# Half of the squares on ScalarE, the statistics of x1 spread out, and two interleaved output groups in an 8-core spectral block

## The chip, the cores and the metric

The kernel runs on all 8 cores of one Trainium2 chip. Its time is the device time of the slowest core in microseconds (us). TensorE multiplies matrices; VectorE, ScalarE and GpSimd work element by element; SyncE (SP) issues the DMA transfers. Each engine runs its own instruction list in order, and engines wait for one another through semaphores.

## What is computed

Sixteen images of 32 x 32 pixels and 384 channels pass two residual layers. `_gn` is a group normalisation over 32 groups of channels.

```
# layer 0
h = relu(gn(x) @ w_pw1) ** 2                    # 384 -> 768 channels; this is also `bias`
f = rfft2(h, axes=(1, 2), norm='ortho')         # 32 x 17 complex, 8 blocks of 96 channels
o1 = relu(complex_matmul(f, w1) + b1)           # per block 96 -> 96
o2 = softshrink(complex_matmul(o1, w2) + b2, 0.01)
x1 = x + (irfft2(o2) + bias) @ w_pw2            # 768 -> 384 channels
# layer 1
c   = conv1x1(gn(x1))                           # 384 -> 16 channels
g   = softmax of the best two of 4 gates, from c averaged over the pixels
out = x1 + conv1x1(sum_i g_i * resize_down(conv3x3(resize_up(c, 2**i))))
```

## The kernel before

Each core makes six passes, b = 0 to 5, one image each: four images that only serve the gates and two of its own. The passes overlap: in pass b, for b > 0 (`tail` in the code), the second half of image b-1 is done beside the first half of image b. What sets the order of work is written out by hand: every engine has a function `iteration(b)` that names its steps in order, and every step waits for counts of semaphores. No planner or scheduler stands behind it.

The steps of a pass, with the engine and the line:

- *pw1* (TensorE, L590 to L592): 16 row tiles n = 0 to 15 of the hidden tensor `hid`, each 128 pixels x 384 channels; n = 0 to 7 are the first half of the channels, n = 8 to 15 the second. Each product of two float32 is made of three matmuls on a high and a low part.
- *relu* (ScalarE, L968) empties the bank of a tile into `hid`, and *square* (GpSimd, L1576) squares it in place. `fold_rows` (VectorE, L1126 and L1128) then makes sum and difference of two neighbouring tiles; it stands at every odd n.
- *transform* (TensorE, L619): twelve groups (tile, parity) a pass of the Fourier transform, 8 matmuls each, all into the same pair of banks, `col_bank`. `fold_copy` (ScalarE, L985) copies one of the two banks, `fold` (VectorE, L1136 and L1138) adds and subtracts the other; its second instruction frees the pair for the next group. `fold_even` (VectorE) and `fold_odd` (GpSimd), L472 to L476, then finish the spectrum of a group. The groups of the first three tiles stand beside tiles n = 8 to 15 of pw1, those of the last three in the units u = 0 to 5.
- *units* u = 0 to 8: the block matmuls. Layer 1 (TensorE, L639, L649), `hidden` (ScalarE, L998 and L1000: a relu, and its high part), `hidden_lo` (GpSimd, L1591: its low part), layer 2 (TensorE, L669 to L682), and `shrunk` (VectorE, L1161 and L1165), four of them a unit, two units later; `shrunk` empties the banks of layer 2.
- `real_columns` (VectorE), `mixed_hi` (ScalarE, L1011) and `mixed_lo` (GpSimd, L1598) prepare the spectrum for *pw2* (TensorE, L702 to L704), which has eight output groups i and six parts k; `mix_lo` has one tile for each k. In each pass the first two groups, i = 4 and 5, and of them the parts k = 0 to 2, stand in unit u = 8 ahead of the last layer 2. `columns` (TensorE, L751) and, a pass later, L791 finish the inverse transform.
- *the statistics of x1* for the second normalisation: `bn_x1` (VectorE, L1203), six instructions a pass, and `aggregate` (L1217), for the image of the pass before, whose x1 is made by `residual` (L1198). The same line L1203 makes the statistics of the next image at the end of a pass.

Of the kernel before, what the change touches and what calls it, by code (L numbers as in the profile page):

```python
# [17 lines left out]
NT = TOK // P  # L18
# [158 lines left out]
def build(nc, x, w_pw1, star, mlp1_in, mlp2_in, w_pw2, c1w, c1b, clw, clb, c2, gate_w, gate_b, tables, stencils, out, at):  # L177
    with ExitStack() as ctx:
# [144 lines left out]
        pw1_ps, relu_sb, square_sb = sem("pw1_ps"), sem("relu_sb"), sem("square_sb")  # L323
# [137 lines left out]
        OUTPUTS = [(j, k, half) for j in range(OWN) for half in range(2) for k in range(KC)]  # L461

# [106 lines left out]
        def _(pe):  # L569
# [141 lines left out]

            def pw2_first(b, j):

                if j == 0:
                    pe.wait_ge(mid_sb, 3 * UNITS * (b + 1))
                    if b == 0:
                        pe.wait_ge(w_pw2_sb, 2 * HT)
                if j == 2 and b == NI - 1:
                    pe.wait_ge(taps_sb, TAPS)
                if j >= 2:  # L720
                    pe.wait_ge(soft_sb, 4 * UNITS * b + 4 * (UNITS - 1) + j - 2)
                pw2_half(b, FIRST_ORDER[j], 0)
# [22 lines left out]
            def columns(b, j):  # L745

                i = OUT_ORDER[j]
                pe.wait_ge(pw2_sb, NP2 * b + max(j + 1, 5))
                if j >= 4:
                    pe.wait_ge(cols_sb, NP2 * b + j - 3)  # L750
                mm(tail_bank[j % 4][:, 0:C], table("col_inv0" if i == 0 else "col_inv"), spectrum_out[i],  # L751
                   start=True, stop=True).then_inc(cols_ps, 1)
# [111 lines left out]
            def iteration(b):  # L864
# [25 lines left out]
                for u in range(UNITS + 1):  # L890
# [12 lines left out]
                    for j in range(2) if last else ():  # L903
                        pw2_first(b, j)
# [56 lines left out]
        def _(act):  # L961
            fn = nc.scalar.activation

            def relu(b, n):
                m, t = divmod(n, NT)
                act.wait_ge(pw1_ps, 2 * NT * b + n + 1)
                source = bank[n] if b == 0 and n < NT else front_bank[n % 2]
                fn(hid_m[m][:, t, :], source[:, 0:HM], ACT.Relu).then_inc(relu_sb, 1)  # L968

# [147 lines left out]
        def _(dve):  # L1117
            v = nc.vector

            def fold_rows(b, n):  # L1120

                m, t = divmod(n, NT)
                upper, lower = hid_m[m][:, t - 1, :], hid_m[m][:, t, :]
                done = NT * b + n // 2 + 1
                dve.wait_ge(square_sb, 2 * done)
                v.tensor_tensor(lower, upper, lower, ALU.add).then_inc(sum_sb, 1)  # L1126
                dve.wait_ge(sum_sb, done)
                v.scalar_tensor_tensor(upper, upper, 2.0, lower, ALU.mult, ALU.subtract).then_inc(hid_ready, 1)  # L1128
# [279 lines left out]
            def iteration(b):  # L1408
# [11 lines left out]
                for n in range(NT, 2 * NT):  # L1420
# [10 lines left out]
                    if tail and n == 2 * NT - 2:  # L1431
                        bn_x1(b - 1, 0)
                for u in range(UNITS + 1):
# [4 lines left out]
                    if tail and u == 6:  # L1438
                        variance(b - 1, gv2_ps, small_bank, var2)
                    if u >= 2:  # L1440
                        shrunk(b, 4 * (u - 2))
                    if own >= 0 and u == UNITS:
                        own_bias(own, small_bank)
                    for group in group_of(u, 0):
                        fold(b, *group)
# [6 lines left out]
                    if tail:  # L1452
                        if u == 0:
                            fold_rows(b, 2 * NT - 1)
                            bn_x1(b - 1, 1)
                            for n in range(2, 2 * KC):
                                bn_x1(b - 1, n)
                            aggregate(b - 1, bn2, mv2)
# [6 lines left out]
                    if tail:  # L1465
                        if u == 7:
# [101 lines left out]
        def _(pool):  # L1568
            g = nc.gpsimd

            def square(b, n):

                m, t = divmod(n, NT)
# [19 lines left out]
            def mixed_lo(b, v):  # L1593

                before = HT * {3: 0, 2: 1, UNITS - 2: 2, UNITS - 1: 3}[v]
                for n, (tile, half) in enumerate(splits_of(v)):
# [12 lines left out]
            def iteration(b):  # L1609
# [10 lines left out]
                for u in range(1, UNITS):  # L1620
                    if 2 <= u <= HT + 1:
                        fold_odd(b, HT + u - 2)
                    if tail and u == 7:
                        rstd(b - 1, var2, rstd2)
                    hidden_lo(b, u)
                    for k in {2: (0,), 3: (1,), 4: (2,), 5: (3, 4), 6: (5,)}.get(u, ()) if not tail else ():
                        w_pw2_rest(k)
                    if u == 7:
                        mixed_lo(b, 3)
# [68 lines left out]
```

## Time and profile before

| what | value |
|---|---|
| median of 3 runs | 832.99 us (832.05 to 833.27) |
| the profiled execution | 830.21 us; span of its slowest core 828.1 us |
| TensorE matmul busy | 767.1 us, 93% of the span |
| VectorE busy | 595.5 us, 72% |
| GpSimd busy | 391.6 us, 47% |
| ScalarE busy | 308.7 us, 37% |

An engine's share is what its instructions take; waiting isn't counted. A span runs from the first to the last instruction of a core. Times in the rows further down are us from the start of the span of core 2, the slowest. PE is TensorE, PEld its weight loads, DVE is VectorE, ACT ScalarE, POOL GpSimd. Where a row of a timeline ends in brackets, the engine stood idle for so long ahead of it, and the name behind the arrow is what it waited for. A row of a stretch gives its bounds and its length, then the busy time of PE, PEld, DVE, ACT and POOL in it (instructions in parentheses), the granted TensorE clock as a share of full speed (PEclk), the DMA share and GB/s.

### The profile page before, as it was taken

To read this page: it belongs to the slowest core of one execution; us is meant where nothing else is said; L and a number is where in the kernel's file an instruction comes from. 1 tells how busy PE (TensorE), PEld (TensorE's weight loads), DVE (VectorE), ACT (ScalarE), POOL (GpSimd) and SP (SyncE) were. 2 spreads that over 40 slices of the span, in tenths; PEclk is the share of its full clock that TensorE was granted. 3 is DMA by queue.
4 is the path that set the end of the run, shared out by engine and by line. 5 is a ranking of instruction groups with operands and counts; after the bars stand their busy time and mean duration, and the time that the engine had idled before them with its cause. 6 is when DMAs were issued, how large, how long until landed. Compare 5 with 4: busy or idle time off the path is not lost.

```text
span 827.9 us, 13332 instructions; the slowest of 8 cores (825.6 to 828.1 us)
## 1 busy us (share of the span) xinstructions
PE 767.1 (93%) x4846; PEld 651.1 (79%) x4846; DVE 595.5 (72%) x1419; ACT 308.7 (37%) x629; POOL 391.6 (47%) x552
## 2 busy tenths in 40 slices
PE   1979899999999999999999999999999999999986
PEld 1967669897779897779897779897778898777953
DVE  5678867468977468977468977468977578975455
ACT  2345441424451424451424451424451424453112
POOL 1448646156546156546156546156546156646000
PEclk9999999999999999999999999999999999999989
DMA  9512100420300430300420300420300420030004
GB/s 238 96 33 75 34 2 21 154 83 15 98 21 21 153 84 15 97 21 21 154 83 14 98 22 21 158 79 14 98 21 21 153 77 21 21 98 21 8 1 152
DMA packets 31667, 54.15 MB, mean 65 GB/s; under 512 B 9812, under 2 KB 21268, under 8 KB 31476
## 3 DMA queue, kind: packets, MB, share of 16 engines
q1 hardware_dynamic: 31604, 53.31, 22.1%
q8 instruction: 39, 0.64, 0.3%
q14 instruction: 24, 0.20, 0.1%
HBM read 32.25 MB, written 11.01 MB: 52 GB/s over the span
## 4 chain that ended last, share of the span: by engine, by line
PE 63%; DVE 17%; issue 6%; POOL 6%; DMA 3%; ACT 3%; SPq 1%; DVEq 0%; POOLq 0%; ACTq 0%
PE bank L619 6%; PE bank L639 5%; PE bank L702 5%; PE bank L704 5%; PE bank L703 5%; PE bank L649 4%; PE bank L590 4%; PE bank L592 4%; PE bank L591 4%; PE bank L682 4%; POOL mix_lo L1598 4%; PE bank L751 3%; PE bank L791 3%; PE bank L669 2%; DVE stat L1203 2%
## 5 line engine op out<-in xcount | busy, mean ns | idle before, releaser
L1576 POOL TENSOR_TENSOR hid<-hid 128x384 f32<-128x384 f32 x96 | 89.7, 938 | 193.8 <-ACT hid L968 193.8
L1591 POOL TENSOR_TENSOR mid_lo<-mid,mid_hi 128x288 fp32r<-128x288 f32 (+1 forms) x144 | 111.5, 780 | 131.3 <-ACT mid_hi L1000 128.6
L702 PE MATMUL bank<-w_pw_hi,mix_hi 128*128 128x384 f32 x288 | 100.2, 348 | 7.0 <-POOL mix_lo L1598 7.0
L1598 POOL TENSOR_TENSOR mix_lo<-mix_soft,mix_hi 128x512 fp32r<-128x512 f32 x72 | 90.5, 1293 | 30.3 <-ACT mix_hi L1011 30.3
L619 PE MATMUL bank<-tab,hid 128*128 128x136 f32 x576 | 82.2, 285 | 18.4 <-DVE mix L1138 15.4
L639 PE MATMUL bank<-spec,w 96*128 96x288 f32 (+1 forms) x384 | 98.4, 399 | 0.0
L704 PE MATMUL bank<-w_pw_hi,mix_lo 128*128 128x384 f32 x288 | 96.8, 336 | 0.0
L703 PE MATMUL bank<-w_pw_lo,mix_hi 128*128 128x384 f32 x288 | 96.8, 336 | 0.0
L619 PEld LDWEIGHTS bank<-tab,hid 128*128 128x128 f32 x576 | 72.1, 190 | 31.0 <-issue 21.3
L590 PE MATMUL bank<-w_pw_hi,xn_hi 128*128 128x384 f32 x264 | 93.2, 353 | 0.0
L592 PE MATMUL bank<-w_pw_hi,xn_lo 128*128 128x384 f32 x264 | 88.7, 336 | 0.0
L591 PE MATMUL bank<-w_pw_lo,xn_hi 128*128 128x384 f32 x264 | 88.6, 336 | 0.0
L968 ACT ACTIVATE hid<-bank 128x384 f32<-128x384 f32 x96 | 47.1, 491 | 101.8 <-PE bank L592 95.1
L1126 DVE TENSOR_TENSOR hid<-hid 128x384 f32<-128x384 f32 x48 | 35.3, 736 | 64.9 <-POOL hid L1576 64.4
L639 PEld LDWEIGHTS bank<-spec,w 96*128 96x128 f32 x384 | 69.4, 189 | 15.7 <-issue 4.4
L998 ACT ACTIVATE mid<-bank,bias1x 128x288 f32<-128x288 f32 (+1 forms) x96 | 46.8, 488 | 82.3 <-PE bank L639 82.3
L1165 DVE SCALAR_TENSOR_TENSOR mix_soft<-bank,below_at,mix_soft 96x288 f32<-96x288 f32 (+1 forms) x144 | 71.6, 497 | 5.1
L1161 DVE SCALAR_TENSOR_TENSOR mix_soft<-bank,bias,spec 96x288 f32<-96x288 f32 (+1 forms) x144 | 70.4, 489 | 3.2 <-PE bank L682 3.2
L985 ACT ACTIVATE mix<-bank 128x272 f32<-128x272 f32 x72 | 28.7, 398 | 101.7 <-PE bank L619 101.6
L702 PEld LDWEIGHTS bank<-w_pw_hi,mix_hi 128*128 128x128 f32 x288 | 54.1, 188 | 12.8 <-POOL mix_lo L1598 8.1
L1000 ACT ACTIVATE mid_hi<-mid 128x288 fp32r<-128x288 f32 (+1 forms) x144 | 62.0, 431 | 4.6
L669 PE MATMUL bank<-mid_hi,w2x_hi 128*96 128x288 f32 (+1 forms) x192 | 59.3, 309 | 3.9 <-POOL mid_lo L1591 1.6
(181 smaller groups left out, 1632.6 us busy)
## 6 DMA issues: line engine op xcount, KB each, us to landing
xin<-in_x SPq DMA_DIRECT2D x33, 512.0 KB, 6.7
by_row<-mix SPq DMA_DIRECT2D x40, 192.0 KB, 5.3
spec<-by_row SPq DMA_DIRECT2D x40, 192.0 KB, 3.9
spec<-spec SPq DMA_DIRECT2D x36, 136.0 KB, 2.3
mix_soft<-spec SPq DMA_DIRECT2D x36, 72.0 KB, 2.0
mix_soft<-spec SPq DMA_DIRECT2D x36, 64.0 KB, 2.0
x_last<-in_x SPq DMA_DIRECT2D x3, 512.0 KB, 6.9
out<-xin SPq DMA_DIRECT2D x6, 256.0 KB, 2.2
```

The source lines that it names most:

```text
L590: mm(o, hi, w_pw1_hi[:, k, cols], start=(k == 0), stop=False)
L591: mm(o, hi, w_pw1_lo[:, k, cols], start=False, stop=False)
L592: i = mm(o, xn_lo[:, k, t], w_pw1_hi[:, k, cols], start=False, stop=(k == KC - 1))
L619: i = mm(col_bank[t // 2][:, t % 2 * 2 * NFOLD:(t % 2 + 1) * 2 * NFOLD], hid_m[m][:, 2 * t + 1 - parity, j * P:(j + 1) * P], fold_table_sb ...
L639: t = mm(o, w1_of[r][:, kb, 0:P], spec[:, slot(kb), r, lo:hi], start=(r == 0), stop=(r == 1))
L669: mm(o, w2x_hi[:, kb, cols], upper, start=True, stop=False)
L702: mm(o, hi, w_pw2_hi[:, k, :], start=(k == 0), stop=False)
L703: mm(o, hi, w_pw2_lo[:, k, :], start=False, stop=False)
L704: t = mm(o, lo, w_pw2_hi[:, k, :], start=False, stop=(k == 2 * HT - 1))
L1576: g.tensor_tensor(r, r, r, ALU.mult).then_inc(square_sb, 1)
L1591: g.tensor_tensor(mid_lo[at_], mid[at_], mid_hi[u // 4][at_], ALU.subtract).then_inc(mid_lo_sb, 1)
L1598: g.tensor_tensor(kept_of(mix_lo[tile], half), kept_of(mix_soft[tile], half), kept_of(mix_hi[:, tile], half), ALU.subtract).then_inc(mix_s ...
```

## The change

Five edits, on four engines:

1. ScalarE squares the odd row tiles, in place and straight behind its `relu` of the same tile; GpSimd keeps the even ones. `fold_rows` waits for both counts.
2. The first two groups of pw2 (`FIRST_ORDER[0:2]`, i = 4 and 5) are no longer made one after the other: for each part k both groups take it in turn (`pw2_two`). On GpSimd the first part of `mixed_lo(b, 3)` goes ahead of `hidden_lo(b, 7)`.
3. `columns` waits for smaller counts of pw2's groups.
4. The six `bn_x1` stand in other places: 0 and 1 at n = 14, 2 behind `fold_rows`(15), 3 and 4 at u = 1 between its two folds, 5 and `aggregate` behind the second fold of u = 1 and its `fold_even`.
5. At u = 3 the first `fold` stands ahead of the first `shrunk` of that unit.

```diff
+        def on_scalar(b, n):
+            return n % 2 == 1
+        def squared_by(scalar, b, n):
+            per_image = [sum(on_scalar(a, t) == scalar for t in range(2 * NT)) for a in range(b)]
+            return sum(per_image) + sum(on_scalar(b, t) == scalar for t in range(n + 1))
...
+            def pw2_two(b):
+                pe.wait_ge(mid_sb, 3 * UNITS * (b + 1))
+                if b == 0:
+                    pe.wait_ge(w_pw2_sb, 2 * HT)
+                for k in range(HT):
+                    for i in FIRST_ORDER[0:2]:
+                        pw2_part(b, i, k)
...
-                pe.wait_ge(pw2_sb, NP2 * b + max(j + 1, 5))
+                pe.wait_ge(pw2_sb, NP2 * b + (2, 2, 4, 5, 5, 6, 7, 8)[j])
...
-                    for j in range(2) if last else ():
-                        pw2_first(b, j)
+                    if last:
+                        pw2_two(b)
...
                 fn(hid_m[m][:, t, :], source[:, 0:HM], ACT.Relu).then_inc(relu_sb, 1)
+                if on_scalar(b, n):
+                    act.wait_ge(relu_sb, 2 * NT * b + n + 1)
+                    fn(hid_m[m][:, t, :], hid_m[m][:, t, :], ACT.Square).then_inc(square_act_sb, 1)
...
-                dve.wait_ge(square_sb, 2 * done)
+                ge(dve, square_sb, squared_by(False, b, n))
+                ge(dve, square_act_sb, squared_by(True, b, n))
...
-                    if tail and n == 2 * NT - 2:
-                        bn_x1(b - 1, 0)
+                    for i in range(2) if tail and n == 2 * NT - 2 else ():
+                        bn_x1(b - 1, i)
...
+                    for group in group_of(u, 0) if u == 3 else ():
+                        fold(b, *group)
                     if u >= 2:
                         shrunk(b, 4 * (u - 2))
...
-                    for group in group_of(u, 0):
+                    for group in group_of(u, 0) if u != 3 else ():
                         fold(b, *group)
...
                             fold_rows(b, 2 * NT - 1)
-                            bn_x1(b - 1, 1)
-                            for n in range(2, 2 * KC):
-                                bn_x1(b - 1, n)
-                            aggregate(b - 1, bn2, mv2)
+                            bn_x1(b - 1, 2)
+                        if u == 1:
+                            bn_x1(b - 1, 3)
+                            bn_x1(b - 1, 4)
...
                     if tail:
+                        if u == 1:
+                            bn_x1(b - 1, 5)
+                            aggregate(b - 1, bn2, mv2)
...
+                if on_scalar(b, n):
+                    return
...
+                    if u == 7:
+                        mixed_lo(b, 3, slice(0, 1))
                     hidden_lo(b, u)
...
                     if u == 7:
-                        mixed_lo(b, 3)
+                        mixed_lo(b, 3, slice(1, HT))
                         mixed_lo(b, 2)
```

VectorE's rows in the first pass with a tail, from n = 13 on to the second fold of u = 1 (`hid` is the hidden tensor, `xin` holds x1, `bank` the transform's bank), before:

```order
L1126 TENSOR_TENSOR hid<-hid 128x384
L1128 SCALAR_TENSOR_TENSOR hid<-hid 128x384
L1203 BN_STATS stat<-xin 128x6
L1126 TENSOR_TENSOR hid<-hid 128x384
L1128 SCALAR_TENSOR_TENSOR hid<-hid 128x384
L1203 BN_STATS stat<-xin 128x6 x5
L1217 BN_AGGR mv<-stat 128x2 x3
L1136 TENSOR_TENSOR mix<-bank,mix 128x272
L1138 TENSOR_TENSOR mix<-bank,mix 128x272
```

The same place now (the lines of the changed kernel lie 9 to 24 further down):

```order
L1143 TENSOR_TENSOR hid<-hid 128x384
L1145 SCALAR_TENSOR_TENSOR hid<-hid 128x384
L1220 BN_STATS stat<-xin 128x6 x2
L1143 TENSOR_TENSOR hid<-hid 128x384
L1145 SCALAR_TENSOR_TENSOR hid<-hid 128x384
L1220 BN_STATS stat<-xin 128x6
L1153 TENSOR_TENSOR mix<-bank,mix 128x272
L1155 TENSOR_TENSOR mix<-bank,mix 128x272
L1220 BN_STATS stat<-xin 128x6 x2
L1153 TENSOR_TENSOR mix<-bank,mix 128x272
L1155 TENSOR_TENSOR mix<-bank,mix 128x272
```

Between the last `fold_rows` and the first fold of u = 1 one statistics row is left of five, and the three aggregating rows have gone further back.

GpSimd's rows in unit u = 7 of the first pass (`mid_lo` is what `hidden_lo` makes), before:

```order
L1603 TENSOR_TENSOR w_pw_lo<-xn_place,w_pw_hi 128x384
L1591 TENSOR_TENSOR mid_lo<-mid,mid_hi_52 128x256 x3
L1598 TENSOR_TENSOR mix_lo_53<-mix_soft_59,mix_hi 128x512
L1598 TENSOR_TENSOR mix_lo_54<-mix_soft_60,mix_hi 128x512
L1598 TENSOR_TENSOR mix_lo_55<-mix_soft_61,mix_hi 128x512
```

And now:

```order
L1627 TENSOR_TENSOR w_pw_lo<-xn_place,w_pw_hi 128x384
L1622 TENSOR_TENSOR mix_lo_53<-mix_soft_59,mix_hi 128x512
L1615 TENSOR_TENSOR mid_lo<-mid,mid_hi_52 128x256 x3
L1622 TENSOR_TENSOR mix_lo_54<-mix_soft_60,mix_hi 128x512
L1622 TENSOR_TENSOR mix_lo_55<-mix_soft_61,mix_hi 128x512
```

The part for k = 0 has moved ahead of the three rows of `hidden_lo`; the other two stand where they stood.

## Rows read from the trace of the kernel before

**Rows 1.** Busy time by stretch: the first and last of five passes with a tail.

```profile
151.75:276.05 124.30, 119.93 (x778) 103.98 (x777) 91.92 (x223) 47.86 (x99) 63.59 (x90) 1.00 0.21 65
648.93:773.00 124.07, 120.66 (x773) 101.24 (x773) 86.98 (x223) 47.85 (x103) 63.07 (x89) 1.00 0.21 64
```

**Rows 2.** Waits of TensorE, all passes: total us, times, longest us.

```profile
PE bank L619 <- DVE mix L1138: 15.4, 15, 1.8
```

**Rows 3.** Timeline of TensorE, pass b=3: start, duration, line, [idle before].

```profile
420.67 1.19 PE L619 MATMUL bank<-tab,hid 128*128 128x136 f32 x8 [0.22 <-DVE hid L1128]
...
449.32 1.17 PE L619 MATMUL bank<-tab,hid 128*128 128x136 f32 x8 [1.31 <-DVE mix L1138]
...
465.11 1.17 PE L619 MATMUL bank<-tab,hid 128*128 128x136 f32 x8 [0.44 <-DVE mix L1138]
...
475.30 0.33 PE L669 MATMUL bank<-mid_hi,w2x_hi 128*96 128x256 f32 x1 [0.41 <-POOL mid_lo L1591]
```

**Rows 4.** Timeline of TensorE, pass b=3, around the first groups of pw2.

```profile
493.71 0.29 PE L682 MATMUL bank<-mid_lo,w2y_hi 64*96 64x288 f32 x2
494.47 0.41 PE L702 MATMUL bank<-w_pw_hi,mix_hi 128*128 128x384 f32 x1 [0.46 <-POOL mix_lo L1598]
...
499.03 0.28 PE L669 MATMUL bank<-mid_hi,w2x_hi 128*96 128x256 f32 x1
...
501.43 0.44 PE L702 MATMUL bank<-w_pw_hi,mix_hi 128*128 128x384 f32 x1
...
504.65 0.34 PE L702 MATMUL bank<-w_pw_hi,mix_hi 128*128 128x384 f32 x1
```

**Rows 5.** Timeline of GpSimd, pass b=3, unit u=7.

```profile
490.46 1.60 POOL L1591 TENSOR_TENSOR mid_lo<-mid,mid_hi 128x256 fp32r<-128x256 f32 x2 [2.08 <-ACT mid_hi L1000]
...
493.04 7.50 POOL L1598 TENSOR_TENSOR mix_lo<-mix_soft,mix_hi 128x512 fp32r<-128x512 f32 x6
```

**Rows 6.** Timeline of ScalarE, pass b=3.

```profile
441.92 0.49 ACT L968 ACTIVATE hid<-bank 128x384 f32<-128x384 f32 x1 [1.07 <-PE bank L592]
...
446.38 0.40 ACT L985 ACTIVATE mix<-bank 128x272 f32<-128x272 f32 x1 [0.42 <-PE bank L619]
...
486.82 1.66 ACT L1011 ACTIVATE mix_hi<-mix_soft 128x512 fp32r<-128x512 f32 x3
```

**Rows 7.** Timeline of VectorE, pass b=3, units u=0 to u=4.

```profile
444.96 3.05 DVE L1203 BATCH_NORM_STATS2 stat<-xin 128x6 f32<-128x512 f32 x5
448.05 0.35 DVE L1217 BATCH_NORM_AGGREGATE mv<-stat 128x2 f32<-128x12 f32 x3
...
451.01 0.44 DVE L1136 TENSOR_TENSOR mix<-bank,mix 128x272 f32<-128x272 f32 x1 [1.84 <-ACT mix L985]
...
455.88 0.44 DVE L1136 TENSOR_TENSOR mix<-bank,mix 128x272 f32<-128x272 f32 x1 [0.88 <-ACT mix L985]
...
474.63 0.51 DVE L1165 SCALAR_TENSOR_TENSOR mix_soft<-bank,below_at,mix_soft 96x288 f32<-96x288 f32 x1
```

**Rows 8.** Timeline of VectorE: `fold_rows` in b=0, and in b=3.

```profile
32.45 1.17 DVE L1126 TENSOR_TENSOR hid<-hid 128x384 f32<-128x384 f32 x1 [6.39 <-POOL hid L1576]
...
410.10 0.56 DVE L1126 TENSOR_TENSOR hid<-hid 128x384 f32<-128x384 f32 x1 [7.54 <-POOL hid L1576]
```

**Rows 9.** Timelines of ScalarE, GpSimd, VectorE and TensorE in pass b=0.

```profile
30.23 4.13 ACT L968 ACTIVATE hid<-bank 128x384 f32<-128x384 f32 x8 [6.19 <-PE bank L609]
...
30.80 11.20 POOL L1576 TENSOR_TENSOR hid<-hid 128x384 f32<-128x384 f32 x11 [15.42 <-ACT hid L968]
...
41.24 1.34 DVE L1402 TENSOR_TENSOR mix<-bank,mix 96x240 f32<-96x240 f32 x4
...
41.37 1.19 PE L619 MATMUL bank<-tab,hid 128*128 128x136 f32 x8 [1.84 <-DVE hid L1128]
...
45.89 1.17 PE L619 MATMUL bank<-tab,hid 128*128 128x136 f32 x8 [1.77 <-DVE mix L1138]
```

**Rows 10.** Groups of ScalarE by line: count, busy us, mean ns, idle before.

```profile
L1097 ACT ACT_TABLE_LOAD x1 | 1.3, 1283 | 0.7 <-PEq L1685 0.7
```

More of the change, by code:

```diff
@@ L322, in build @@
         xn_whole, xn_hi_sb, split_hi = sem("xn_whole"), sem("xn_hi_sb"), sem("split_hi")
-        pw1_ps, relu_sb, square_sb = sem("pw1_ps"), sem("relu_sb"), sem("square_sb")
+        pw1_ps, relu_sb, square_sb, square_act_sb = sem("pw1_ps"), sem("relu_sb"), sem("square_sb"), sem("square_act_sb")
         sum_sb, hid_ready = sem("sum_sb"), sem("hid_ready")
@@ L710, in pw2_half @@
                     pw2_part(b, i, k)
+            def pw2_two(b):
[5 more added lines that the diff above has]
+                        pw2_part(b, i, k)
             def pw2_first(b, j):
[L714 to L717, printed above, removed]
                 if j == 2 and b == NI - 1:
                     pe.wait_ge(taps_sb, TAPS)
-                if j >= 2:
-                    pe.wait_ge(soft_sb, 4 * UNITS * b + 4 * (UNITS - 1) + j - 2)
+                pe.wait_ge(soft_sb, 4 * UNITS * b + 4 * (UNITS - 1) + j - 2)
                 pw2_half(b, FIRST_ORDER[j], 0)
@@ L1591, in hidden_lo, with mixed_lo @@
                     g.tensor_tensor(mid_lo[at_], mid[at_], mid_hi[u // 4][at_], ALU.subtract).then_inc(mid_lo_sb, 1)
-            def mixed_lo(b, v):
+            def mixed_lo(b, v, some=slice(0, HT)):
                 before = HT * {3: 0, 2: 1, UNITS - 2: 2, UNITS - 1: 3}[v]
-                for n, (tile, half) in enumerate(splits_of(v)):
+                for n, (tile, half) in list(enumerate(splits_of(v)))[some]:
                     pool.wait_ge(mix_hi_sb, SPLITS * b + before + n + 1)
```

## The prediction

> **What bounds the kernel now.** I began with the table of stretches, one row for each pass. In the five passes that carry an older image's tail, TensorE is busy 119.9 to 120.7 of 124.1 to 124.3 us at a granted clock of 1.00, while VectorE has 92 us and ScalarE 48 us to do [rows 1]. So the end is set by TensorE, and only what it stands idle for can be won: some 4 us a pass, if no matmul is removed, and none is. The table of waits says whom it waits for most: 15 times for `fold`, which empties the one pair of banks that the transforms write, 15.4 us together [rows 2]. The timeline of TensorE in pass b=3 gives the places, which return in b=1, 2 and 4 within 0.1 us: the first transform (420.67, idle 0.22, `fold_rows`), transform (1,1) (449.32, idle 1.31, `fold`), one in u=3 (465.11, idle 0.44), layer 2 waiting for a bank that `shrunk` must empty (475.30, idle 0.41) [rows 3], and the first group of pw2 (494.47, idle 0.46, and two pauses like it behind) [rows 4].
>
> Idle time understates such a pause. Undisturbed matmuls overlap: 18 of them pass in 3.22 us (501.43 to 504.65), 0.18 each, while each shows 0.34 [rows 4]. So a pause costs its idle time and some 0.16 us of lost overlap.
>
> **The first groups of pw2.** Before, group 4 takes the parts k=0, 1, 2 of `mix_lo` and then group 5 takes them again, so that 9 matmuls stand against three subtractions of 1.25 us (7.50 for six), which GpSimd starts at 493.04, once `hidden_lo` is through [rows 4, 5]. The last layer 2 matmul starts at 493.71 and would be followed 0.22 later, at 493.93. The 18 matmuls end at 499.03: 5.10 us, where 3.22 do: 1.88 lost. The change does two things. GpSimd makes part k=0 while it stands idle (2.08 us ahead of 490.46), since ScalarE's three `mix_hi` begin at 486.82 and take 0.55 each [rows 5, 6]: 1.25 fits into 2.08, so `hidden_lo` isn't delayed. The parts k=1, 2 then end at 494.29 and 495.54. And each part now feeds six matmuls (1.07 us): k=0 runs from 493.93, k=1 is wanted at 495.00, k=2 at 496.07, 0.7 and 0.5 us after they are there. Gain 1.88 in every pass, 1.9 in b=0; in the last pass I take 0.8, where the pause is one third of this. If part 0 came late, after `hidden_lo`, interleaving alone would still save most of 0.8; bounds 0.8 to 1.9.
>
> **The statistics of x1.** Before, VectorE does `fold_rows`(15), then five `bn_stats` (3.05 us, 0.61 each) and three `aggregate` rows (0.35), and only then, at 448.4, the fold of group (1,0); ScalarE's copy for it had begun at 446.38 and takes 0.40 [rows 6, 7]. The transform behind it starts at 449.32 and lost 1.31 + 0.15 = 1.46 us [rows 3]. After, one `bn_stats` stands between: 444.96 + 0.61 = 445.6, so the fold starts with the copy's end at 446.8 and takes 0.9: ready at 447.7, while the transform is due at 447.86. The 1.46 goes. What is late next is VectorE itself. Two `bn_stats` (1.2) run in its wait of 1.84 us ahead of the next fold [rows 7], free of charge; the last one and the `aggregate` (0.95) fall behind `fold_even` where TensorE's work comes 1.46 earlier: I get the next `shrunk` 0.6 late against that, and the fold of 455.88 at about 454.4. From 455.88 to 475.14 VectorE has no idle time, 19.26 us [rows 7], and its end is what layer 2 waits for at 475.30 [rows 3]. That stretch moves by 1.4, less 0.3 which the fold that now goes ahead of `shrunk` in u=3 must wait for ScalarE's copy (it takes away the pause at 465.11, but layer 2 pays that back ten us later). So not 1.46 + 0.59 but 1.1 to 1.2 is kept. Bounds: 0, if the stretch doesn't move at all, and 2.5, if layer 2's wait goes too (1.46 + 0.59 + 0.4). I take 1.2, since the solid stretch is the row that it is nearest to.
>
> **Squares on ScalarE.** 48 of 96 squares leave GpSimd. On ScalarE one is an activation of the same 128x384 tile as `relu`, 0.49 us [rows 6], in an engine that is idle over half of each pass [rows 1]; eight a pass are 3.9 us. At u=0 the square of tile 15 stands ahead of the first `hidden` and delays it by 0.1 at most; that has slack. The gain: `fold_rows` no longer waits for two GpSimd squares in a row (1.02 each in [rows 9]), and its two instructions take 0.56 us each where GpSimd rests, against 1.17 beside its squares [rows 8]. In the tail passes this opens the first transform: idle 0.22 + 0.16, about 0.4; in b=5, where that wait is not among those above 0.2, I take half, 0.2. `fold_rows`(15) keeps its time: one more `bn_stats` ahead of it (0.6), fewer contended rows behind. I put nothing there, plus or minus 0.15.
>
> In b=0 it is more, as eight tiles come at once: ScalarE's eight `relu` start at 30.23, 0.52 apart; GpSimd needs 11.20 us for eleven squares from 30.80; TensorE idles 1.84 ahead of 41.37 and 1.77 ahead of 45.89 [rows 9]. After: twelve activations of 0.52 end at 36.4; `fold_rows`(7) then takes 1.2 to 2.2, ends by 38.3, and the transform starts when TensorE gets there, 41.37 − 1.84 = 39.53. VectorE needs from 41.24 to 45.89 for what follows up to the next transform, 4.65 us [rows 9]: 38.3 + 4.65 = 42.95, so that one starts 2.9 earlier than 45.89. The chain behind it (copies, the weights that ScalarE splits, the folds) moves with it. Gain 2.9, bounds 1.8 (the first wait alone) and 3.6 (both).
>
> A square might need a function table of its own. The one table load in this trace took 1283 ns and serves copy, identity, `relu` and the exponential [rows 10]. If each change between `relu` and square cost one, sixteen loads a pass would be 20.5 us on ScalarE, in the very steps where it has 1 us of room, and the pass would grow by over 10 us. The instruction listing of the changed program holds a single load, at the start, so I put nothing. (The Trainium skill, ScalarE: Activation LUTs, section What `ACT_TABLE_LOAD` costs, gives about 2.66 us for each switch to another set; by that it would be 43 us a pass. The trace agrees with its 1283 ns for the load itself.)
>
> **The rest.** `columns` may start on smaller counts, but it starts at 400.19 straight behind pw2 with no wait ahead, so it is worth nothing. No DMA is added or moved on any queue; the pieces are issued when `shrunk` is done, and come earlier by as much as it does.
>
> **Sum.** b=0: 2.9 + 1.9 = 4.8. Four passes b=1 to 4: 0.4 + 1.2 + 1.9 = 3.5 each, 13.9 in all with the unrounded terms. b=5: 0.2 + 1.2 + 0.8 = 2.2. Together 20.9 us. The profiled execution took 830.21, which becomes 809.3; the median of the runs, 832.99, is 2.8 higher and becomes 812.1. I predict **812**.
>
> **Rivals.** (A) VectorE eats the gain in u=1 to u=4: its solid stretch of 19.26 us starts where it did, as `aggregate` and the last `bn_stats` push it. For it: they stand directly ahead of that stretch. Against: 1.84 and 0.88 us of idle time there [rows 7]. Then 1.2 falls out of five passes (6 us): 818. (B) VectorE's stretch gets shorter as well, so that nearly all of TensorE's 4 us a pass goes, and b=0's later waits too: 2 more in each of the five: 802. Against: nothing in the rows shortens `shrunk` or `fold_even`. (C) Part 0 of `mix_lo` doesn't fit, and the pauses of pw2 stay: 5 passes x 1.9: 822. (D), the other side: TensorE's clock. It is granted 1.00, its level of 2.4 GHz, in all five passes, 96% busy [rows 1]; with fewer pauses the engine stands at work still denser. If that brought spells of the lower level, 1.2 GHz, in these passes, with their 600 us of matmuls, each 1% of them would add 6 us; from 3.5% on (20.9/600) the gain is lost, and a tenth gives 812 + 60 = 872. Against it: eight cores at 96% without a spell. (The Trainium skill, TensorE: Matmul & The Clock Gate, Part 1, tells of a peak-current limiter that takes a die to 13/16 of its clock once three of its cores run dense matmuls; by that the five passes would take some 139 us longer, an estimate. This trace, with eight such cores at 1.00, does not agree.)
>
> **Numbers.** Forecast 0.62, A 0.17, B 0.12, C 0.03, D 0.03, no effect to speak of 0.03. The bounds of the unknown costs, 5 passes x 0.8 and 1 in b=0, put the forecast within 805 and 818; with A whole and the nearer half of B the range is **804 to 820**. A measurement of this kernel can tell about 0.2% (1.7 us) from nothing: faster 0.93, same 0.03, slower 0.04 (D and a mishap).
>
> **What would show it.** TensorE's idle ahead of transform (1,1) gone; pw2's first 18 matmuls in 3.2 us without a wait; the first transform of b=0 at 39.5 and the second near 43; the waits for `shrunk` in u=4 still there, somewhat longer; the tail passes 120.8 us each. Wrong if those waits grow to 1.5 us (A), if layer 2's are gone and the passes fall below 119.5 (B), if `hidden` on ScalarE slips behind squares, or if the clock's row falls below 1.00 (D).

## The result, and the profile after the change

The changed kernel takes 806.67 us (median of four runs; the kernel before 832.52 beside it), a ratio of 0.9687 with a 95% interval of 0.967 to 0.9704: 26 us or 3.1% faster. One of the four runs, 889.92 us, was slow, with one die at a lower clock, and the ratio leaves it out. The forecast was 812, its range 804 to 820. The profiled execution took 805.82 us, 24.4 less than that of before.

Two passes with a tail, the second of them b=3, in the view by stretches. They answer to [rows 1]:

```profile
core 0: us, PE busy (x) PEld busy (x) DVE busy (x) ACT busy (x) POOL busy (x), PEclk, DMA share, GB/s
146.64:266.90 120.26, 119.12 (x778) 104.08 (x777) 89.37 (x223) 51.98 (x107) 56.35 (x82) 1.00 0.22 68
387.68:507.95 120.27, 119.13 (x778) 104.09 (x777) 89.37 (x223) 51.97 (x107) 56.36 (x82) 1.00 0.22 67
```

These passes are 4.0 us shorter (b=2, in which the slowest core lost 0.4, most of it at L583, 3.6). TensorE is busy for 119.1 of 120.3 us and its granted clock is still 1.00, the level of 2.4 GHz. ScalarE took on 4.1 us, eight squares of 0.52; GpSimd gave up 7.2 us; VectorE lost 2.5 us of busy time although it has the same 223 instructions, of which the runs below show where a part came from.

The table of TensorE's waits names `fold` 4 times where it was 15 [rows 2], and all four are in pass 0:

```profile
PE bank L628 <- DVE mix L1155: 5.1, 4, 2.3
...
PE bank L678 <- DVE mix_soft L1182: 2.7, 7, 0.4
PE bank L678 <- DVE spec L1182: 1.8, 6, 0.4
```

`mix_lo` has left the table: no matmul of pw2 waits. What is left in a tail pass is layer 2 (L678) waiting for `shrunk` (L1182), and one wait of 0.4 us at a small product outside these steps (L583 in b=1 to 4, L846 in b=5), which stood there before too. The timeline of TensorE in b=3 shows the places of [rows 3]:

```profile
432.08 1.19 PE L628 MATMUL bank<-tab,hid 128*128 128x136 f32 x8
434.86 1.17 PE L628 MATMUL bank<-tab,hid 128*128 128x136 f32 x8
...
450.07 1.17 PE L628 MATMUL bank<-tab,hid 128*128 128x136 f32 x8
...
459.69 0.33 PE L678 MATMUL bank<-mid_hi,w2x_hi 128*96 128x256 f32 x1 [0.29 <-DVE spec L1182]
...
460.66 0.33 PE L678 MATMUL bank<-mid_hi,w2x_hi 128*96 128x256 f32 x1 [0.41 <-DVE mix_soft L1182]
```

The transforms of u=1 now follow one another in 2.78 us, where the rows of before had 4.23 (445.09 to 449.32), and the one in u=3 waits for nothing. Layer 2's two pauses stayed: 0.29 and 0.41, where the kernel before has 0.19 and 0.41. The first groups of pw2, which answer to [rows 4]:

```profile
479.30 0.45 PE L711 MATMUL bank<-w_pw_hi,mix_hi 128*128 128x384 f32 x1
...
482.53 0.28 PE L678 MATMUL bank<-mid_hi,w2x_hi 128*96 128x256 f32 x1
```

From the first matmul to the one behind the eighteenth it is 3.23 us, against the 3.22 of an undisturbed group of 18. GpSimd's side of it, which answers to [rows 5]:

```profile
473.71 1.49 POOL L1622 TENSOR_TENSOR mix_lo<-mix_soft,mix_hi 128x512 fp32r<-128x512 f32 x1
475.82 1.60 POOL L1615 TENSOR_TENSOR mid_lo<-mid,mid_hi 128x256 fp32r<-128x256 f32 x2 [0.62 <-ACT mid_hi L1016]
477.71 0.73 POOL L1615 TENSOR_TENSOR mid_lo<-mid,mid_hi 128x256 fp32r<-128x256 f32 x1 [0.29 <-ACT mid_hi L1016]
478.40 6.28 POOL L1622 TENSOR_TENSOR mix_lo<-mix_soft,mix_hi 128x512 fp32r<-128x512 f32 x5
```

The early part took 1.49 us (the prediction put 1.25) and left 0.62 idle ahead of `hidden_lo`, which therefore was not delayed. VectorE in u=1 to u=4, which answers to [rows 7]:

```profile
433.80 0.44 DVE L1153 TENSOR_TENSOR mix<-bank,mix 128x272 f32<-128x272 f32 x1 [1.26 <-ACT mix L1001]
...
436.55 0.44 DVE L1153 TENSOR_TENSOR mix<-bank,mix 128x272 f32<-128x272 f32 x1 [0.65 <-ACT mix L1001]
...
441.42 0.44 DVE L1153 TENSOR_TENSOR mix<-bank,mix 128x272 f32<-128x272 f32 x1 [0.28 <-ACT mix L1001]
...
449.01 0.44 DVE L1153 TENSOR_TENSOR mix<-bank,mix 128x272 f32<-128x272 f32 x1 [0.24 <-ACT mix L1001]
...
454.29 0.80 DVE L481 TENSOR_TENSOR spec<-mix 128x136 f32<-128x136 f32 x2
...
460.00 0.51 DVE L1182 SCALAR_TENSOR_TENSOR mix_soft<-bank,below_at,mix_soft 96x288 f32<-96x288 f32 x1
```

The folds wait for ScalarE's copies, no longer behind the statistics. From the fold at 441.42 to the end of `shrunk` at 460.51 it is 19.09 us, 0.24 of them idle: 18.85 of work where [rows 7] had 19.26. One row of the kernel before, in the same view, tells what shrank, the first two instructions of the last `fold_even`:

```profile
468.42 1.30 DVE L472 TENSOR_TENSOR spec<-mix 128x136 f32<-128x136 f32 x2
```

1.30 us have become 0.80. GpSimd's rows beside it tell the two cases apart. Before:

```profile
468.34 0.73 POOL L1591 TENSOR_TENSOR mid_lo<-mid,mid_hi 128x256 fp32r<-128x256 f32 x1 [1.90 <-ACT mid_hi L1000]
469.03 1.03 POOL L472 TENSOR_TENSOR spec<-mix 128x136 f32<-128x136 f32 x2
```

And now:

```profile
453.30 0.73 POOL L1615 TENSOR_TENSOR mid_lo<-mid,mid_hi 128x256 fp32r<-128x256 f32 x1 [1.32 <-ACT mid_hi L1016]
454.45 0.97 POOL L481 TENSOR_TENSOR spec<-mix 128x136 f32<-128x136 f32 x2 [0.42 <-DVE mix L1155]
```

Before, GpSimd worked through VectorE's two instructions; now it is done with `mid_lo` before they start (454.29) and rests until 454.45. ScalarE's groups by line, which answer to [rows 10]:

```profile
L984 ACT ACTIVATE hid<-hid 128x384 f32<-128x384 f32 x48 | 25.2, 524 | 1.5
...
L1113 ACT ACT_TABLE_LOAD x1 | 1.3, 1283 | 0.7 <-PEq L1711 0.7
```

48 squares stand among 96 `relu`, and one table was loaded, once.

### The profile page after: what moved, and what is told of

Same layout as the page of the kernel before. It is cut to its first block, busy times and chain, and to the rows that moved or that the text cites. A ratio compares the mean times of both kernels' runs of the same rounds, so it can differ in the third digit from the quotient of the medians.

```text
span 803.7 us, 13379 instructions; the slowest of 8 cores (801.9 to 803.9 us)
## 1 busy us (share of the span) xinstructions
PE 761.9 (95%) x4846; PEld 651.4 (81%) x4846; DVE 579.5 (72%) x1419; ACT 332.8 (41%) x677; POOL 347.6 (43%) x504
## 4 chain that ended last, share of the span: by engine, by line
PE 72%; DVE 14%; issue 6%; DMA 3%; ACT 2%; SPq 1%; POOL 1%; DVEq 0%; POOLq 0%; ACTq 0%
PE bank L648 8%; PE bank L628 7%; PE bank L711 5%; PE bank L713 5%; PE bank L712 5%; PE bank L691 5%; PE bank L658 4%; PE bank L599 4%; PE bank L601 4%; PE bank L600 4%; PE bank L804 3%; PE bank L764 3%; PE bank L678 3%; DVE mix_soft L1182 2%; PE bank L680 2%
## 5 line engine op out<-in xcount | busy, mean ns | idle before, releaser
L1600 POOL TENSOR_TENSOR hid<-hid 128x384 f32<-128x384 f32 x48 | 43.9, 915 | 228.8 <-ACT hid L981 228.8
L1182 DVE SCALAR_TENSOR_TENSOR mix_soft<-bank,below_at,mix_soft 96x288 f32<-96x288 f32 (+1 forms) x144 | 71.6, 497 | 5.1
L1143 DVE TENSOR_TENSOR hid<-hid 128x384 f32<-128x384 f32 x48 | 27.6, 575 | 63.2 <-ACT hid L984 63.1
L678 PE MATMUL bank<-mid_hi,w2x_hi 128*96 128x288 f32 (+1 forms) x192 | 59.5, 310 | 5.0 <-DVE mix_soft L1182 2.7
L1027 ACT ACTIVATE mix_hi<-mix_soft 128x512 fp32r<-128x512 f32 x72 | 40.0, 618 | 47.0 <-DVE mix_soft L1196 45.0
```

What stands on the lines that cost most here:

```text
L678: mm(o, w2x_hi[:, kb, cols], upper, start=True, stop=False)
L1182: v.scalar_tensor_tensor(into, z, below_at[:, kb, part:part + 1], into, ALU.min, ALU.add).then_inc(soft_sb, 1)
```

## The experiments

All ratios are to the kernel before, run beside it on the same chip; the whole change stands at 0.9687. The last experiment ran on another chip than the other eleven. The edits are shown against the changed kernel, whose lines they undo or extend. First, what each edit brings.

**Squares alone.** Edits 2 to 5 undone.

```diff
-                for k in range(HT):
-                    for i in FIRST_ORDER[0:2]:
+                for i in FIRST_ORDER[0:2]:
+                    for k in range(HT):
                         pw2_part(b, i, k)
...
-                        mixed_lo(b, 3, slice(0, 1))
...
-                            bn_x1(b - 1, 2)
+                            for i in range(1, 2 * KC):
+                                bn_x1(b - 1, i)
+                            aggregate(b - 1, bn2, mv2)
```

> Only the odd squares on ScalarE; the other four edits are undone. The theory of the sum (each edit has its own waits, and they add up): in the trace of the whole change the first transform of a tail pass came 0.3 us earlier and the stretch up to the transform of u=0 another 0.2; five passes give 2.5, and pass 0 about 2.5 to 2.9: 5 to 5.5 us faster than before, ratio 0.9935. The wait of TensorE ahead of the transform in u=1 stays at 1.3 us. The rival, that the squares also shorten VectorE's work in u=1 to u=4 (less beside GpSimd), expects that the pauses for layer 2 go in each tail pass, 0.9 us more each: 10 us, ratio 0.988.

Measured: 0.9915 (0.9898 to 0.9931), 7 us, between the two. Layer 2's pauses did not go, so the rival's mechanism is out. What lies above the sum sits in u=1, where the pause of 1.31 [rows 3] did not stay. TensorE in a tail pass of this run:

```profile
445.37 1.17 PE L628 MATMUL bank<-tab,hid 128*128 128x136 f32 x8 [0.72 <-DVE mix L1155]
```

`fold_rows`(15) has its squares earlier, and the five statistics behind it move with it: 0.6 us a pass. Where nothing disturbs a core, a tail pass of this run takes 123.2 us, 1.1 less than before, so the 7 us are, if anything, less than the squares are worth: in its slowest core, and in core 6, the granted clock fell to half for a short spell in two tail passes, which then took some 124.8 us.

**The pw2 groups alone** (edits 2 and 3): `on_scalar` returns False, and the statistics and the fold stand as before.

> Only the interleaved first groups of pw2, with the first part of mixed_lo moved forward on GpSimd, and the smaller counts of columns; squares, statistics and the order in u=3 as before. The theory of the sum: 1.88 us in each of pass 0 to 4 and 0.8 in pass 5, columns nothing: 10.2 us, ratio 0.9877. The rival, that the part of mix_lo comes in time only because the other edits bring real_columns and ScalarE's mix_hi forward, expects that the first of the three pauses stays: 1 us a pass, 5 us in all, ratio 0.994.

Measured: 0.9874 (0.9855 to 0.9893), 10.5 us. The sum is right.

**The statistics alone** (edits 4 and 5).

> Only the statistics of x1 spread out and the earlier fold in u=3; squares, pw2 and columns as before. The theory of the sum: 1.45 + 0.58 - 0.4 = 1.6 us a tail pass, as in the trace of the whole change, and 8 us in five, ratio 0.990. The rival, that the squares on ScalarE are needed for it (GpSimd's square of the last tile, and the second bn_stats ahead of fold_rows(15), delay that by 0.6): 1.0 a pass, 5 us, ratio 0.994.

Measured: 0.9911 (0.9895 to 0.9926), 7.4 us, 8 within the interval. But the rival saw a part of it: the transform of u=0 starts 7.71 us behind the one ahead of it, 0.29 later than before (7.42), and an undisturbed tail pass wins 1.3, not 1.6.

The three ratios add up: 0.85 + 1.26 + 0.89 = 3.0% of the 3.1, each give or take 0.2. The traces are sharper. An undisturbed tail pass takes 124.3 us before and is 1.1 shorter with the squares alone, 1.9 with the pw2 groups and 1.3 with the statistics: 4.3, for 4.0 with all of them, because squares and statistics both shorten the wait in u=1.

**All but the squares.**

```diff
         def on_scalar(b, n):
-            return n % 2 == 1
+            return False
```

> The whole change, but all squares on GpSimd. The theory of the sum: the gain of 26 us less 5 to 5.5 for the squares, so 20.5 us faster than before, ratio 0.9755. If the squares are needed by the spread statistics as well (the rival of the run with the statistics alone), 17 to 18 us, ratio 0.979. VectorE's solid stretch from the first fold of u=2 to the end of u=4 tells more: 18.9 us as after the change, if its shortening comes from the order in u=3; 19.3 as before, if it comes from the squares.

Measured: 0.9781 (0.9766 to 0.9797), 18.2 us, on the rival's side. So beside the spread statistics the squares are worth 7.8 us, not 5. Most of the difference is the transform of u=0; TensorE in b=3 of this run:

```profile
438.39 1.19 PE L628 MATMUL bank<-tab,hid 128*128 128x136 f32 x8 [0.44 <-DVE hid L1145]
```

With two `bn_stats` ahead of `fold_rows`(15) and the square of tile 15 on GpSimd, this transform waits 0.44. It starts 7.71 us behind the one ahead of it, where the whole change has 7.21: 0.5 us a pass, 2.5 in five. On VectorE, the last `fold_even` begins with 0.80 us here too, so its shortening does not come from the squares.

**Without the earlier fold in u=3.**

```diff
-                    for group in group_of(u, 0) if u == 3 else ():
-                        fold(b, *group)
...
-                    for group in group_of(u, 0) if u != 3 else ():
+                    for group in group_of(u, 0):
```

> The whole change, but in u=3 the fold stands behind the first shrunk again, as before. Theory: the earlier fold took away the pause of 0.58 us ahead of the transform in u=3, and layer 2 in u=4 pays 0.4 of it back, so undoing it costs 0.2 us a pass at most, 1 us in all: ratio to before 0.970, and the waits for layer 2 in u=4 shrink from 0.29 and 0.41 to about 0.2 and 0.4. VectorE's solid stretch (from the first fold of u=2 on) stays at 18.9 us. The rival, that this order is what shortened that stretch (less of VectorE's fold_even beside GpSimd), expects it back at 19.3, and 0.6 us a pass, 3 to 4 us, ratio 0.973.

Measured: 0.9712 (0.9696 to 0.9727), 2 us, an interval that touches that of the whole change. The trace is sharper: from the transform of u=0 to the matmuls right behind layer 2 in u=4 a tail pass takes 29.15 us, against 28.98, and pass 0 lost 0.44: 1.3 in all, near the theory's 1. But the rival was right on the mechanism. VectorE's last `fold_even` in this run:

```profile
456.95 1.30 DVE L481 TENSOR_TENSOR spec<-mix 128x136 f32<-128x136 f32 x2
```

It is back at 1.30: the order in u=3 is what makes it 0.80. Its gain of 0.5 on VectorE, less 0.24 of waiting for a copy, leaves TensorE 0.17 us a tail pass.

**Without the early part** and **without the interleaving**, the halves of edit 2.

```diff
-                        mixed_lo(b, 3, slice(0, 1))
...
-                        mixed_lo(b, 3, slice(1, HT))
+                        mixed_lo(b, 3)
```

> The whole change, but GpSimd makes the first part of mixed_lo behind hidden_lo again; the two groups stay interleaved. Theory: the parts are ready 1.25, 2.5 and 3.75 us after hidden_lo's end, and six matmuls take 1.07, so that each part is waited for: 0.36, 0.2 and 0.2 us, and with the lost overlap some 1.0 of the 1.88 us a pass is lost: 5 us in all, ratio 0.9745. The rival, that interleaving alone does it, expects no difference to the whole change, 0.9687.

> The whole change, but the two first groups of pw2 one after the other again; the early part on GpSimd stays. Theory: part 0 is there, part 1 is wanted after 3 matmuls (0.53 us) and is just there, part 2 is waited for 0.55 us: with the lost overlap 0.75 a pass, 4 us in all, ratio 0.9735. The rival, that the early part alone does it, expects 0.9687.

Measured: 0.9746 (0.973 to 0.9761) without the early part, 0.9724 (0.9708 to 0.9739) without the interleaving (the loops as in the first diff): 4.9 and 3.1 us lost, against 5 and 4 expected. One row of each, the first of the two:

```profile
483.48 0.41 PE L711 MATMUL bank<-w_pw_hi,mix_hi 128*128 128x384 f32 x1 [0.47 <-POOL mix_lo L1622]
```

```profile
486.24 0.44 PE L711 MATMUL bank<-w_pw_hi,mix_hi 128*128 128x384 f32 x1 [0.37 <-POOL mix_lo L1622]
```

The first waits for part 0, the second for part 2 in the first group. Each half alone wins a part of it; only both together leave no pause.

**The old counts for `columns`**, `max(j + 1, 5)`.

> The whole change with the old counts for columns, max(j+1, 5). Nothing was seen to wait there, so no difference to the whole change: ratio 0.9687, within 0.2%. The rival, that columns had been held back without its showing in the trace, expects up to 1 us a pass: 0.974.

Measured: 0.9704 (0.9687 to 0.9721). The interval reaches to 0.9687, so the time doesn't decide it. In the trace `columns` (L764) start at 146.7 in pass 1, as in the changed kernel, with no idle time ahead, and the slowest core of this run waited 2.0 us for late transfers at L804, where the slowest of the changed kernel waited for none: that is of the size of the difference. Passes b=3 and 4, without such a wait, take 120.3 us in both. The edit moves nothing that these traces show.

**A better version: layer 2's last pauses.** The profile says that VectorE works without a pause into the `shrunk` of u=4, with `fold_even` of the last tile right ahead of them.

```diff
+                    if u == 4:
+                        fold_even(b, 2 * HT - 1)
                     for group in group_of(u, 1):
                         fold(b, *group)
-                        fold_even(b, group[0])
+                        if u != 3:
+                            fold_even(b, group[0])
```

> The whole change, and fold_even of the last tile, 2.25 us of VectorE, moved from the end of u=3 to behind the four shrunk of u=4. If layer 2 in u=4 waits only because VectorE works through without a pause up to these shrunk, they end 1.4 us earlier (as early as their matmuls let them), the two waits of 0.29 and 0.41 with their lost overlap go: 1.0 us in each of five passes, 1.5 in pass 0, where there are three, 6.5 us in all, ratio to before 0.961, 800.5 us. The rival: the last tile's spectrum is then late for the transfers that layer 1 of u=6 waits for, or the shrunk of u=5 start late by the 2.25 us, and the waits stand one unit further on: no change, ratio 0.9687.

Measured: 0.9641 (0.9625 to 0.9656), 803.39 us; half of the 6.5. The pauses are gone in all tail passes, which take 119.2 us, 1.1 less; pass 0 won about 1.0. But the last pass lost 2.05 in the slowest core. TensorE and ScalarE there:

```profile
713.70 1.08 PE L658 MATMUL bank<-spec,w 96*64 96x256 f32 x8 [1.66 <-ACT mid L1014]
```

```profile
711.62 1.67 ACT L1027 ACTIVATE mix_hi<-mix_soft 128x512 fp32r<-128x512 f32 x3 [2.95 <-DMA mix_soft<-spec]
```

ScalarE stands at `mixed_hi` for pieces that a DMA brings, and `hidden`, queued behind it, keeps TensorE waiting. The 2.05 are not this wait alone: right behind it the core's granted clock fell to half, as in two of the other three cores that paused there. The stretch of the slowest core:

```profile
715.10:718.50 3.40, 3.40 (x17) 3.04 (x17) 1.45 (x6) 2.19 (x5) 3.29 (x4) 0.51 0.03 5
```

In this pass alone SP issues a reload of x, 3 x 512 KB, ahead of those pieces.

```diff
-                if not more:
-                    load(b, x_last, x_again)
                 for m in range(2):
                     move_last(b, m)
+                if not more:
+                    load(b, x_last, x_again)
```

> The run with the last tile's fold_even behind shrunk, and in the last pass the reload of x (three transfers of 512 KB) issued behind all pieces of mix_soft. In the trace of the former run four of eight cores, the longest ones, lost 1.1 to 1.9 us in the last pass, in the unit u=6, where ScalarE's mixed_hi waits for those pieces and holds hidden up. Theory: the pieces queue behind the reload; without it the wait goes in all cores and the slowest are as short as the shortest: 2 us less than that run, 801.5 us, ratio to before 0.962. The rival, that pieces are late by themselves (issued behind the last tile's move), expects the wait unchanged and 0.9641.

Measured: 0.9631 (0.9613 to 0.9649), 802.17 us. The wait at L658 is gone in all eight cores, so the queue was the cause, but the time is no clearer than "same or 1 us less". What is left are waits of up to 1.4 us at L804, in three cores, for the regrouped rows of the image before, which some cores have in every run. Core 0:

```profile
PE bank L804 <- DMA spec<-by_row: 1.4, 1, 1.4
```

The two slowest, cores 4 and 6, lost their clock for longer than the others in pass 0 (below).

**Pass 0.** The same idea as edit 4, for the two instructions that split layer 2's weights.

```diff
                         layer2_biases()
+                    elif u == 1:
+                        layer2_lows()          # the two splits, taken out of layer2_biases
```

> As the run before it, and in pass 0 the two instructions that split layer 2's weights on VectorE (1.74 and 0.94 us) moved from ahead of the first fold of u=1 to behind it: what the change did to the statistics in the later passes, done to pass 0. Theory: the pause of 1.46 us ahead of the transform in u=1 goes, with 0.16 of lost overlap, and layer 2 still has its weights in time: 1.6 us less, 800 us, ratio 0.960. The rival: layer 2 waits for the split weights instead, as much as was won: no difference to the run before it.

Measured: 0.9621 (0.96 to 0.9641), no clear difference. The pause of 1.46 ahead of the transform went, and a new one, of 0.84 to 1.16 by core, stands at layer 2, which takes back most of it, as the rival says (in core 2 the second split ends at 66.40, and the matmul starts at 66.50). The slowest core:

```profile
64.67 1.17 PE L628 MATMUL bank<-tab,hid 128*128 128x136 f32 x8
...
67.69 0.34 PE L678 MATMUL bank<-mid_hi,w2x_hi 128*96 128x288 f32 x1 [0.85 <-issue]
```

What remained odd was the clock: in pass 0 some cores spent a few microseconds at a lower level in every run so far that has squares on ScalarE. The changed kernel's core 4 and core 0, TensorE's rows behind the same pause:

```profile
55.23 1.49 PE L628 MATMUL bank<-tab,hid 128*128 128x136 f32 x8 [2.33 <-DVE mix L1155]
56.51 3.51 PE L648 MATMUL bank<-spec,w 96*128 96x288 f32 x8
```

```profile
56.69 1.17 PE L628 MATMUL bank<-tab,hid 128*128 128x136 f32 x8 [2.33 <-DVE mix L1155]
57.69 2.11 PE L648 MATMUL bank<-spec,w 96*128 96x288 f32 x8
```

The last experiment (against the run with the load behind the pieces) takes that pause away, and shortens the next one from 1.46 to 0.60.

```diff
                     relu(b, n)
+                    if not tail and n == 2 * NT - 1:
+                        second_hi()            # w2x_hi and w2y_hi, taken out of signed_weights
                     for group in groups_beside(b, n):
...
                         layer2_biases()        # only the first split is left in it
+                    elif u == 1:
+                        layer2_low(1, w2y_lo, w2y_hi, w2y_raw)
```

> As the run with the last load behind the pieces, and in pass 0 ScalarE makes the high parts of layer 2's weights (1.49 and 0.83 us) only after the last relu, not ahead of the fifth copy; of the two splits on VectorE the second stands behind the first fold of u=1. In all runs with squares on ScalarE the pause of TensorE ahead of the transform that follows is 2.33 us, and between 56 and 72 us several cores show a mean granted clock of 0.68 to 0.90; without these squares the pause is 1.75 us and of 24 cores in three runs none does. Theory: the clock falls behind the longer pause. With the pause at 0.4 us, the clock is 1.00 in all cores there, and pass 0 is 1.9 us shorter by the pause, 0.9 by the next one, and 1 to 2 us in the cores that had lost the clock: 3.5 us less than that run, 798.5 us, ratio to before 0.959. The rival: the clock falls for the burst of transfers in the same microseconds (the weights of pw2, 0.9 of the DMA engines busy), which stays: the cores keep showing 0.7 to 0.9 there, and 2 us are won, 0.961.

Measured: 0.9584 (0.9528 to 0.964), 799.69 us, the lowest median of all. The interval holds 0.959, the rival's 0.961 and the 0.9631 of the run it builds on, so the time decides nothing; the rows do. The clock is 1.00 in all eight cores; core 4, by stretch:

```profile
56.00:72.00 16.00, 14.59 (x98) 10.81 (x99) 14.99 (x31) 9.28 (x23) 13.02 (x20) 1.00 0.20 56
```

against, in the changed kernel,

```profile
56.00:72.00 16.00, 16.00 (x95) 12.28 (x94) 13.73 (x32) 8.94 (x21) 12.54 (x23) 0.90 0.23 73
```

The burst of transfers is still there (a DMA share of 0.20 to 0.42 in these 16 us, by core; 0.23 to 0.35 in the changed kernel), and the kernel before has it too (0.32 to 0.36) without a fall, so it was not the cause. Nor was the next pause by itself: in the run with the splits moved it was gone, the 2.33 stayed, and five cores fell. That the pause of 2.33 is the cause rests on this one run, made on another chip, and on the count of cores over all runs (last section). From the first transform to the first `columns`, pass 0 takes 104.8 us in every core here, against 105.9 to 109.2 in the run it builds on; three shorter pauses (0.72, 0.58 and 0.60) stand in the old one's place.

## Why the prediction held, and where it was off

The direction, the range and the main mechanisms held; of the steps, one had a term at nothing that was not nothing, and one shut out a gain that came. The forecast was 5.3 us too high (5.4 from the unrounded 812.1). The range held because half of rival B had been put into it: the bounds of the unknown costs, 5 x 0.8 and 1, make 807 to 817 and not the 805 to 818 that were written, and 806.67 lies just below them.

**pw2: as forecast.** 1.87 us a tail pass (1.88 expected), and neither half of the edit is enough, as the waits of its two halves show. (With both groups served by each part, and part 0 made in idle time, no pause was left.)

**Squares: the step "`fold_rows`(15) keeps its time, I put nothing there" was too small.** The stretch up to the transform of u=0 became 0.21 us shorter instead of staying (7.42 to 7.21), and this hides two terms of opposite sign: with the statistics moved and all squares on GpSimd it grew by 0.29 (to 7.71, in the run without squares), and the squares on ScalarE gave 0.5 back. The first transform of a pass won 0.29, not 0.4. In pass 0 the second transform came at 43.55, for 42.95 forecast. Pass 0 as a whole won 4.85 us in the slowest cores for 4.8, and that is in part luck: the fold of u=3 stands earlier in pass 0 too, where the sum has no term for it, and in the run with the statistics alone pass 0 is 0.65 shorter from its first transform to the first `columns`. With 7 us alone and 7.8 on top of the rest the squares are worth more than the 4.7 that the sum gave them (2.9, 4 x 0.4 and 0.2).

**u=1 to u=4: the mechanism was right, the term was 1.2 and measured 1.63.** By the transforms' starts, 1.45 were won in u=1 and 0.58 in u=3, and layer 2 in u=4 paid 0.40 back, where the term of 1.2 left 0.8 for that. VectorE's solid stretch is the limit, as the sum said, but it also got shorter, by 0.4, which I had excluded ("nothing in the rows shortens `shrunk` or `fold_even`"). The fold moved ahead of `shrunk` shifts the last `fold_even` against GpSimd's rows, and its first two instructions take 0.80 instead of 1.30. This is a part of rival B. Rival A, that the gain is lost entirely, is out, as VectorE waits for copies (0.28 and 0.24) inside and ahead of its stretch.

**The last pass gave 2.9, not 2.2**: the two misses above recur there.

**The offset.** I carried 2.8 us from the profiled execution to the median; after the change it is 0.85 (806.67 against 805.82). In the traces the gain is 24.4 for a forecast of 20.9; the other 1.9 us of the miss are this difference between executions, which no edit made. Of the 3.5 in the traces, 0.9 lie behind the last matmul (6.8 us there before, 5.9 now), where no edit stands either, and b=2 gave 0.4 back. The rest, some 3, are the terms above.

Rival C did not come: the early part fit with 0.62 to spare. The table load did not come: one load in the trace. (The Trainium skill, ScalarE: Activation LUTs, section Table sets: the hidden batching unit, tells that tables are loaded as sets of functions, so that functions of one set alternate without a load; the trace agrees for copy, `relu`, square and the exponential, with one load of 1283 ns.) Rival D did not come: in the tail passes of the changed kernel TensorE, 99% busy on eight cores, was granted 1.00 throughout. What the prediction put against it, eight cores without a spell, is misread, as [rows 1] shows one core: in the trace of before cores 1 and 4 were granted half the clock for a short spell in b=4, and that pass takes them 125.9 us, not 124.3. Core 1, right behind its third pause of pw2:

```profile
622.60:626.00 3.40, 3.40 (x12) 3.40 (x12) 0.56 (x2) 0.00 (x0) 3.40 (x3) 0.51 0.27 65
```

So it went the other way round: the spells stand right behind pauses, and the change took these pauses away. In the three traces that have all three pauses of pw2 (before, the squares alone, the statistics alone) 6 of 24 cores had such a spell behind them, in the eleven others none at this place. In pass 0 the change made a pause longer: ScalarE's fifth copy stands behind 4.4 us of weight splitting, and as the squares bring everything ahead of it forward, the pause ahead of the transform grows from 1.75 to 2.33.

What stays open: why some cores lose the clock behind this pause and others, with the same 2.33, don't; and how much of the spread of 1 to 2 us between runs is the transfers of `by_row`, for which some cores wait up to 2.0 us, in the kernel before as well; and whether the chip has a part in the clock of the last experiment.

## What to carry to other kernels

When an engine is busy 96% of the time, list its pauses, and price each by start-to-start times, not by idle time alone; then follow each to the instruction that stands needlessly ahead of the one it waits for. Parts of an order can be costed one by one and added, but put in what a moved instruction stands beside on the other engine: here two terms of 0.5 us a pass came from that alone, and two edits shared a part of one wait. Read the clock of every core and not only of the slowest: here pauses cost some cores their clock as well. After a pause is gone, look at the DMA queue and at the first, unrepeated pass, since the next limits were there.

## What the runs showed of the hardware

- VectorE's elementwise instructions slow down beside GpSimd's: in `fold_rows` 0.56 us alone and 1.17 beside squares [rows 8]; two instructions of `fold_even` 0.80 us where GpSimd rests at their start and 1.30 where it works through them. A square on ScalarE in place, waiting for the `relu` directly ahead of it, takes 0.52 us; the `relu` itself takes 0.49.
- The granted clock can fall from 1.00 to 0.50, the level of 1.2 GHz, behind a pause within a program that is otherwise busy. In pass 0 of the four kernels with all squares on GpSimd every core paused 1.75 us, and of 32 cores one fell (in the run with the statistics alone, and only behind the next pause, of 1.46); in the nine with the pause at 2.33 four to seven of eight cores fell (a mean of 0.68 to 0.90 between 56 and 72 us); in the run without this pause none of eight did. It also fell in 6 of 24 cores right behind the three pauses of 0.4 to 0.5 us at pw2, and in none of 88 without all three. Eight matmuls of layer 1 behind the pause of 2.33 took 3.51 us for 2.11.
- What a fall costs depends on what follows. In the changed kernel core 2 was granted 0.50 from 57.4 to 60.8 us and yet needs 107.0 us from the first transform of pass 0 to the first `columns`, where cores that did not fall need 106.9: its next pause, 1.46 in the others, is gone. Core 1, which fell only behind that next pause, needs 108.5. In the run with the last load behind the pieces core 4 was granted 0.50 from 58 to 66 us and 0.72 from 66 to 70, and needs 109.2, against 105.9 in the core that did not fall.
